# Row sums of x, centered projection rows and shifted score blocks moved between engines and DMA

**Trace summary.** The page is one execution under the profiler, slowest core; times in us unless marked ns, Lnnn a source line. Parts: engine busy times, 40 slices in busy tenths (PEclk is TensorE's granted clock), DMA queues, the critical chain, the costliest instruction groups (busy, mean ns, idle before and its releaser), DMA issues.

```text
span 4279.2 us, 78994 instructions; the slowest of 8 cores (4245.2 to 4279.2 us)
## 1 busy us (share of the span) xinstructions
PE 3988.6 (93%) x24600; PEld 2315.4 (54%) x24600; DVE 2743.5 (64%) x3764; ACT 2058.9 (48%) x3771; POOL 1485.9 (35%) x1459
## 2 busy tenths in 40 slices
PE   6998999999999796959999899999999998999998
PEld 3444444468888685847777544444444443444443
DVE  3454445547777574735566678878896997456654
ACT  2233333346666563622222367777777775222332
POOL 0001102114445444235555434333333332333452
PEclk9999999999999898979999999999999998999999
DMA  9367767455474643467877644453535343233324
GB/s 214 90 163 168 149 171 165 154 133 157 148 172 151 147 151 117 142 156 204 219 217 207 171 107 113 109 120 92 124 89 128 86 118 114 79 116 104 106 96 139
DMA packets 437639, 599.63 MB, mean 140 GB/s; under 512 B 24851, under 2 KB 315156, under 8 KB 424612
## 3 DMA queue, kind: packets, MB, share of 16 engines
q1 hardware_dynamic: 304452, 409.73, 30.1%
q0 software_dynamic: 109232, 134.52, 18.0%
q10 hardware_dynamic: 23552, 50.34, 3.6%
HBM read 525.42 MB, written 143.00 MB: 156 GB/s over the span
## 4 chain that ended last, share of the span: by engine, by line
PE 62%; DMA 19%; issue 6%; POOL 6%; DVE 4%; ACT 2%; SPq 1%; ACTq 0%; POOLq 0%; DVEq 0%
PE pO L2822 10%; DMA xstg<-x_fm 8%; PE pXb L2247 7%; PE pXa L2247 7%; DMA xacc<-x_fm 4%; PE pFb L659 4%; PE pFa L659 4%; PE pYb L2247 3%; PE pZ L2247 3%; PE pYa L2247 3%; POOL xacc L1445 3%; PE pQY L1093 2%; PE pQXb L1093 2%; PE pQXc L1093 2%; DMA ybf<-ybf_s 2%
## 5 line engine op out<-in xcount | busy, mean ns | idle before, releaser
L2822 PE MATMUL pO<-waoT,opr 128*128 128x512 bf16 x2048 | 511.6, 379 | 0.0
L2337 ACT ACTIVATE wst<-pXb,wrt 128x128 bf16<-128x128 f32 x576 | 381.1, 1035 | 155.1 <-PE pXb L2247 155.1
L2337 ACT ACTIVATE wst<-pXa,wrt 128x128 bf16<-128x128 f32 x576 | 380.8, 1034 | 149.9 <-PE pXa L2247 149.9
L1584 POOL TENSOR_TENSOR ysum<-ybf 128x1024 bf16<-128x1024 bf16 x96 | 207.9, 2166 | 700.5 <-PE pXb L2247 358.5
L2822 PEld LDWEIGHTS pO<-waoT,opr 128*128 128x128 bf16 x2048 | 198.2, 98 | 233.7 <-issue 7.7
L1843 ACT ACTIVATE asq<-rb 128x512 bf16<-128x512 f32 x128 | 74.4, 622 | 387.8 <-DVE rb L1936 365.5
L2664 POOL TENSOR_TENSOR psum_q<-psum_q,asq 128x512 f32<-128x512 f32 x112 | 136.3, 1217 | 296.4 <-ACT asq L2960 296.4
L1579 POOL TENSOR_TENSOR ysum<-ybf 128x1024 bf16<-128x1024 bf16 x96 | 222.4, 2317 | 32.1 <-DMA ybf<-ybf_s 31.3
L2960 ACT ACTIVATE asq<-a 128x512 bf16<-128x512 f32 x104 | 65.5, 630 | 321.6 <-DVE a L2889 321.6
L2420 DVE TENSOR_REDUCE acc<-wst 128x128 f32<-128x2048 bf16 x96 | 193.8, 2019 | 27.5 <-DVE wst L2414 27.5
L2420 DVE TENSOR_REDUCE accf<-wst 128x128 f32<-128x2048 bf16 x96 | 193.9, 2019 | 26.8 <-DVE wst L2414 26.8
(11 more groups left out here) (349 smaller groups left out, 9318.8 us busy)
## 6 DMA issues: line engine op xcount, KB each, us to landing
ybf<-ybf_s SPq DMA_DIRECT2D x96, 1024.0 KB, 6.3
xb<-xbf_s SPq DMA_DIRECT2D x46, 2048.0 KB, 9.4
rb<-x_fm SPq DMA_DIRECT2D x128, 256.0 KB, 4.2
y_s<-rb SPq DMA_DIRECT2D x128, 256.0 KB, 3.4
ys<-y_s SPq DMA_DIRECT2D x128, 256.0 KB, 2.8
z_fm<-a SPq DMA_DIRECT2D x52, 512.0 KB, 3.1
xstg<-x_fm POOLq DMA_DIRECT2D x144, 128.0 KB, 3.0
xbf_s<-xb SPq DMA_DIRECT2D x8, 2048.0 KB, 9.2
```

Source lines behind the costliest of these rows:

```text
L1584: e.tensor_tensor(ysum[:, 2, :, :], y_quarter(w, 0, 0), y_quarter(w, 1, 0), ALU.subtract).then_inc(s_yp, 1)
L2337: op = e.activation(dst[:, :, s0 + i], by_expert(src[:])[:, :, i], AF.Copy, scale=wrt[:, g, c + i:c + i + 1])
L2822: mm = e.matmul(pO2[:, n % 2, :], opr(ei)[:, k * 128:(k + 1) * 128], waoT(c)[:, ei, :], start=(ei == 0), stop=(ei == E - 1))
```

**Timings so far.**

- median of 3 runs: 4289.41 us (4284.91 to 4298.23)
- the profiled execution's own time: 4280.86 us
- span of its slowest core: 4279.2 us
- spans of its 8 cores: 4245.2 to 4279.2 us
- TensorE busy (matmul): 3988.6 us, 93% of the span
- VectorE, ScalarE, GpSimd busy: 2743.5, 2058.9, 1485.9 us

**Reference program.**

```python
# per batch element: x is 4096 tokens x 2048 features, float32
# layer 0, first half: linear attention, 16 heads of 128
Q = relu(x @ wq.T) / SCALE;  K = relu(x @ wk.T) / SCALE;  V = x @ wv.T;  U = silu(x @ wu.T)
KV = einsum('bhld,bhle->bhde', K, V);  O = einsum('bhld,bhde->bhle', Q, KV)
O = srms_norm(O) * U
x = layernorm(x + O @ wo.T)
# second half: routed attention with one head of 128 and 16 experts
w = routed softmax weights of (l2norm(x) @ l2norm(sim_matrix) - sigmoid(gates))
q, k, v = (sum over experts e of w[n, e] * (x @ proj[e]) for q_proj, k_proj, v_proj)
scores = where(causal, q @ k.T / sqrt(128), -1e9);  ao = softmax(scores) @ v
x = layernorm(x + sum over e of (w[n, e] * ao) @ o_proj[e])
```

**Modification.** Four things are changed.

- The sums of x: the host also hands over x by tokens (x_tm). For each of 32 blocks of 128 tokens, eight pieces (128 tokens by 256 features) are loaded onto the same tile, the last seven with an accumulating DMA; three tiles are in flight. ScalarE sums each tile's row into one column of xsumt, and later spreads the columns on a diagonal for the matmul that gives the mean. The loads are tied to the units: four pieces a unit in six of every ten units.
- The copy of the first mixing weights to bf16 in HBM is issued in four parts at units 20, 40, 50 and 80 of the Q and U stage, and no longer together after the sums of x.
- In the K and V stage GpSimd, and no longer ScalarE, centers the rows of oproj and wo.
- In attention, for blocks of 128 keys wholly below the diagonal, every second one gets its shift from VectorE (added in PSUM) in place of the second matmul. One more matmul and one copy for each 512 queries make the shift's tile.

```diff
+            def center_row(h):
+                e.wait_ge(s_os, 2 * h + 2)
+                if h > 0:
+                    e.wait_ge(s_opw, 16 * h)
+                e.tensor_scalar(opcb[:], opst[:],
+                                omean[:, h % E:h % E + 1], None,
+                                ALU.subtract).then_inc(s_oc, 1)
...
+                for h in range(NOC):
+                    if w == (3 * h + 19) // 2:
+                        center_row(h)
...
-                    e.wait_ge(s_os, 2 * h)
-                    if h > 1:
-                        e.wait_ge(s_opw, 16 * (h - 1))
-                    m = (h - 1) % E
-                    e.activation(opcb[:], opst[:], AF.Identity,
-                                 bias=omean[:, m:m + 1]).then_inc(s_oc, 1)
                     e.wait_ge(s_oc, h)
...
+        def x_diagonal(e, c):
+            for b in range(4):
+                dst = xsl if c else xacc
+                e.activation(dst[:, 128 * b:128 * b + 128], identf[:],
+                             AF.Copy, scale=xsumt[:, 4 * c + b:4 * c + b + 1]
+                             ).then_inc(s_xmc, 1)
...
+                for b in range(NT):
+                    if r == 10 * (b // 3) + 12 + b % 3:
+                        row_sum(e, b)
...
+                if r == NU - 4:
+                    e.wait_ge(s_xsm, NT)
+                    x_diagonal(e, 0)
...
+        def load_piece(e, q):
+            b, s = 3 * (q // 24) + q % 3, q // 3 % 8
+            if b >= NT:
+                return
+            src = x_tm[128 * b:128 * b + 128, 256 * s:256 * s + 256]
+            if s == 0:
+                if b >= 3:
+                    e.wait_ge(s_xsm, b - 2)
+                e.dma_start(x_rows(b), src).then_inc(s_xsg[b % 3], 16)
             else:
+                e.wait_ge(s_xsg[b % 3], 16 * (b // 3 * 8 + s))
+                e.dma_start(x_rows(b), src, accum_op=ALU.add
+                            ).then_inc(s_xsg[b % 3], 16)
+
+        def row_sum(e, b):
+            e.wait_ge(s_xsg[b % 3], 16 * (b // 3 * 8 + 8))
+            e.activation(x_rows(b), x_rows(b), AF.Copy,
+                         accum_out=xsumt[:, b:b + 1]).then_inc(s_xsm, 1)
...
-                if v == 1:
-                    stage_x(e, 0)
-                    stage_x(e, 1)
-                if v > 0:
-                    for q in range(10 * v - 10, min(10 * v, NXB)):
-                        sum_x(e, q)
-                if v == 27:
-                    for q in range(4):
-                        e.dma_start(
-                            wq0_s[:, 4 * q:4 * q + 4, :],
-                            fmap(pallh["pallq"])[:, 4 * q:4 * q + 4, 0:1024]
-                        ).then_inc(s_xss, 16)
+                if r >= 4 and (r - 4) % 10 < 6:
+                    e.wait_ge(s_p[4], KU + r)
+                    n = 24 * ((r - 4) // 10) + 4 * ((r - 4) % 10)
+                    for q in range(n, n + 4):
+                        load_piece(e, q)
+                if r in (20, 40, 50, 80):
+                    q = (20, 40, 50, 80).index(r)
+                    e.dma_start(
+                        wq0_s[:, 4 * q:4 * q + 4, :],
+                        fmap(pallh["pallq"])[:, 4 * q:4 * q + 4, 0:1024]
+                    ).then_inc(s_xss, 16)
...
+        def on_vector(T, kb):
+            return kb < 4 * T and kb % 2 == 1
...
+            def shift_bcast(T):
+                e.matmul(pM[:], ones128[:], m2[:], start=True,
+                         stop=True).then_inc(s_mt, 1)
...
-                mm = e.matmul(dst[:, q0:512], ones128[:], m2[:, q0:512],
-                              start=False, stop=(kb < 4 * T))
+                if not plain:
+                    mm = e.matmul(dst[:, q0:512], ones128[:],
+                                  m2[:, q0:512], start=False,
+                                  stop=(kb < 4 * T))
...
+            def shift_all(T):
+                e.wait_ge(s_mt, 2 * T + 1)
+                e.tensor_copy(shb[:], pM[:]).then_inc(s_hi, 1)
+
+            def shift(T, kb):
+                e.wait_ge(s_sT, c0(T) + kb + 1)
+                e.wait_ge(s_hi, hi0(T) + 3)
+                dst = pS[:, (4 * (T + 1) + kb) % 2, :]
+                e.tensor_tensor(dst, dst, shb[:],
+                                ALU.add).then_inc(s_shv, 1)
```

More of the change, by code:

```diff
@@ L35, in build_program @@
     x_fm = nc.dram_tensor("x_fm", [D, L], F32, kind="ExternalInput").ap()
+    x_tm = nc.dram_tensor("x_tm", [L, D], F32, kind="ExternalInput").ap()
     wT = {k: nc.dram_tensor(k, [D, D], F32, kind="ExternalInput").ap()
@@ L55, in build_program @@
                            kind="Internal").ap()
-    xsum_s = nc.dram_tensor("xsum_s", [8, 128, 512], F32,
-                            kind="Internal").ap()
     ev_s = nc.dram_tensor("ev_s", [8, 128, 512], F32, kind="Internal").ap()
@@ L135, in build_program @@
         rtk = at("rtk", [128, 4, 4])
+        xsumt = at("xsumt", [128, NT])
         ar0_off = top[0]
@@ L260, in build_program @@
         assert top[0] <= vtm_off
+        shb = at("shb", [128, 512], off=vtm_off + 8192)
+        assert top[0] <= top_off
         psum_p = at("psum_p", [128, 512], off=simn_off)
@@ L439, in build_program @@
         s_qo = sem("q_of_odd_head")
-        s_xsg = [sem(f"x_block_for_mean_staged{i}") for i in range(2)]
-        s_xsm = sem("x_block_summed")
-        s_xss = sem("x_sums_and_first_mix_weights_stored")
+        s_xsg = [sem(f"x_piece_for_mean_staged{i}") for i in range(3)]
+        s_xsm = sem("x_rows_summed")
         s_wsp = sem("wo_slot4_weight_sums")
+        s_xss = sem("first_mix_weights_stored")
         KU = 60
@@ L534, in po_kv @@
                 load_rows(1, 4 * g, 4, s_wp[g])
[L535 to L544, removed]
+            for w in range(KU):
+                for q in range(2, 8):
+                    if w == (2 if q == 2 else wino_of[last_use[q - 2]] + 2):
+                        load_x(q)
+                for gr in (2, 3):
+                    if w == wino_of[last_of[gr - 2]] + 2:
+                        wait_unit(e, last_of[gr - 2])
+                        for g in range(4):
+                            load_rows(gr, 2 * g, 2, s_wp[g])
+                            load_rows(gr, 8 + 2 * g, 2, s_wp[g])
+                if w == wino_of[last_of[2]] + 2:
+                    wait_unit(e, last_of[2])
+                    for i in range(4):
+                        load_slot(e, 0, i)
+                for h in range(NOC):
+                    if w == (3 * h + 19) // 2:
+                        center_row(h)
             for i in range(4):
@@ L865, in center @@
                                 osum[:, h % E:h % E + 1],
-                                -1.0 / D, None, ALU.mult
-                                ).then_inc(s_os, 1)
+                                1.0 / D, None, ALU.mult).then_inc(s_os, 1)
             def plain_v(t):
@@ L1011, in build_program @@
         s_xmp = sem("x_mean_on_all_rows")
-        s_xmc = sem("x_mean_copied")
-        s_lg = sem("logits_of_unit")
+        s_xmc = sem("x_mean_scalar_step")
+        s_lg = sem("squares_and_logits_of_unit")
         s_var = sem("mean_square_copied")
@@ L1111, in o_product @@
                 if x == 126:
-                    e.wait_ge(s_xmc, 1)
+                    e.wait_ge(s_xmc, 5)
                 e.matmul(pO[h % 2][:], KVb[:, 4 * (v // 8) + h, :],
@@ L1144, in pe_qu @@
                     e.wait_ge(s_const, 160)
-                    e.wait_ge(s_xsm, NXB)
+                    e.wait_ge(s_xmc, 4)
                     e.matmul(pOa[:], o1d[:], xacc[:], start=True,
@@ L1247, in ac_qu @@
                     copy_p5(r)
+                for b in range(NT):
+                    if r == 10 * (b // 3) + 12 + b % 3:
+                        row_sum(e, b)
                 if 1 <= r < NU:
                     copy_u3(r - 1)
-                if r == NU - 2:
+                if r == NU - 4:
+                    e.wait_ge(s_xsm, NT)
+                    x_diagonal(e, 0)
+                elif r == NU - 2:
                     e.wait_ge(s_xmp, 1)
@@ L1412, in ve_qu @@
             ve_wo(e, c22, clamp, scale, gate)
[L1414 to L1433, removed]
-            else:
[L1435 to L1449, removed]
-                            ).then_inc(s_xss, 16)
[L1451 to L1454, removed]
+        NXB = 8 * NT
@@ new lines, in x_rows @@
+        def x_rows(b):
+            return xstg[:] if b % 3 == 2 else \
+                xacc[:, 256 * (b % 3):256 * (b % 3) + 256]
+        def load_piece(e, q):
[7 more added lines that the diff above has]
+                e.dma_start(x_rows(b), src).then_inc(s_xsg[b % 3], 16)
+            else:
+                e.wait_ge(s_xsg[b % 3], 16 * (b // 3 * 8 + s))
+                e.dma_start(x_rows(b), src, accum_op=ALU.add
+                            ).then_inc(s_xsg[b % 3], 16)
@@ L1456, in po_qu @@
+        def row_sum(e, b):
+            e.wait_ge(s_xsg[b % 3], 16 * (b // 3 * 8 + 8))
+            e.activation(x_rows(b), x_rows(b), AF.Copy,
```

(85 more changed lines are left out.)

**Estimate beforehand.** TensorE, busy in 93% of the span, was taken to bound the kernel. Gains of 107 us (waits), 8 us (centering) and 5 us (attention) sum to 120 us; 3 us given back: 4172 us, between 4130 and 4225 us.

**Outcome.** Slower: a run takes 1.1% more time than it did.

The changed kernel took 4324.51 and 4344.51 us, beside 4283.96 to 4298.23 us for the kernel before. Their ratio is 1.0106 (95% interval 1.0055 to 1.0157): slower by about 1%, where a gain of 2.7% was forecast.

What follows compares the result with a forecast made beforehand.

Steps and rivals of the forecast that it cites:

- The move: K and V stage: ScalarE loses 63.8 us of centering, off TensorE's path except its waits for ScalarE's copies; gain 8 us.
- TensorE's waits of 67 us behind late weight slots: Q and U stage: with adds out of GpSimd's queue and three loads in flight, the whole 67 us goes.
- 6 us for the last sums of x: TensorE's wait of 6 us for the last sums goes too.
- the 73 us of the forecast: The waits of 67 us in the Q and U stage and 6 us for the last sums, both forecast gone.
- the term for the collision: Slots loading between accumulating pieces can hold ScalarE a little at its row sums; 3 us given back.
- 34 of its 42 us: Start of the wo stage: with the mixing-weight copy done early, TensorE's wait for centered x loses 34 us.
- the 8 us that the forecast left: Same wait for centered x: a slot load of some 8 us, GpSimd's four sums and the centering remain.
- Attention was to give 5 us: Attention: 56 matmuls go and 7 come, 10.6 us less; VectorE's shifts of 0.69 us give about half back.
- The strongest way to a slower kernel: Accumulating loads of 12 us and more make ScalarE wait at row sums, 11 times 30 us: about 4450 us; slower, 0.06.

**Why the prediction was wrong.**

The main cause of the loss is that the centering of the rows went from ScalarE to GpSimd. One row takes 5.7 us there in place of 2.0 us, and ScalarE, which takes its instructions in order, still had to wait for each row before it could issue its store. That held its copies, and TensorE behind them. With ScalarE centering again and all else as changed, the K and V stage went from 1012.1 back to 923.6 us and the kernel to 0.9868 of the kernel before; with the centering alone moved (and GpSimd's loads there tied to the units), the kernel before went to 4386.45 us, its K and V stage from 917.0 to 1016.5 us.

- *The move was forecast to free ScalarE of 63.8 us and to give 8 us.* This is the step that failed, in sign. It counted what ScalarE would no longer do and left its wait for the row in place. ScalarE was freed of 64 us of work and of 35 us of waiting in front of it, and stood 163 us longer before its copies (203.6 for 40.7 us). TensorE's waits for ScalarE in the stage went from 27 to 101 us (slowest cores). The time of the row on GpSimd was never put into the sum.
- *That GpSimd was otherwise nearly idle there was taken for no cost at all.* GpSimd's operation also slowed VectorE: a sum with two inputs in SBUF took 3.88 us beside it; in the kernel before, that sum takes 0.73 us in the mean. With ScalarE centering and work of the same size put on GpSimd with nobody waiting for it, the stage lost 26 us; the other 63 of the 88.5 us that ScalarE's centering gave back are ScalarE's wait, by difference. The page "SBUF — State Buffer" of the Trainium skill, in its section "SBUF: two separate sides", says that VectorE with two SBUF inputs and a GpSimd operation that reads SBUF share a pair of ports, and that the later one "fully blocks". The trace agrees in the main: the first sum of this kind after GpSimd had begun was held for about 3.2 us, though it ended 1.2 us before the end that the profile shows for GpSimd's operation.
- *A wait was priced at its own length.* After one wait of 3.88 us for ScalarE, eight matmuls took 3.57 us, the next eight of a product 2.97 us, and eight a few microseconds later 1.89 us; the granted clock was 1.00 before the wait, 0.50 (1.2 of 2.4 GHz) from 570 to 573 us, and 1.00 again from 576 us. From 300 to 900 us it was 0.92 in the kernel after and 0.97 in the kernel before (slowest cores). In the mean of the eight cores TensorE's waits from 130 us to the end of the stage grew by 66 us (38.8 to 105.1) and the stage by 95. The lower clock goes the right way to make up the rest; no run takes it apart.
- *TensorE's waits of 67 us behind late weight slots, and of 6 us for the last sums of x, were forecast to go.* They did go: they are no longer among TensorE's waits. But 54 us came back behind ScalarE, which was held at its row sums, and for that only 3 us had been set aside. Loads of x took 3.0 us before (median); a piece issued behind a slot's loads took 18.57 us, and the first row sum comes only three units after the last pieces. The stage gained 18 us. With the slot loads moved to units without pieces it gained 67 us (855.0 for 921.9 us), near the 73 us of the forecast. The mechanism was right, and the term for the collision was mis-sized by some 50 us.
- *At the start of the wo stage TensorE's wait for the centered x was to lose 34 of its 42 us.* The stage gained 24 us. The copy of the first mixing weights is out of the way, but TensorE still waited 21.6 us. GpSimd's timeline there has 4.3 us of issuing, 7.5 us until the slot landed, four sums of 2.1 us each, and the next issue and the centering: the 8 us that the forecast left cover the slot's load alone, and the sums and the issuing come on top.
- *Attention was to give 5 us, by 49 matmuls fewer and about half of that lost to VectorE's shifts.* It gave 4.5 us: in the mean of the cores TensorE was busy there for 8.2 us less (631.8 to 623.6) and idle for 3.7 us more (14.9 to 18.6). VectorE's 56 shifts took 0.698 us each.

The strongest way to a slower kernel had been seen in slow accumulating loads, at 12 us and more each. The pieces, seven of eight of them accumulating, landed in 4.2 us (median of those onto xacc); that way was not taken, except where pieces met the slots. Its price did not add up either: 11 times 30 us on top of 4172 us give 4502 us, not 4450.

The two repairs were not run together. If their gains add, ScalarE centering (4235.86 us) with the slot loads apart (43 us less for the kernel) would take about 4193 us; this is an estimate.

**What to carry to other kernels.**

When work moves off an engine that takes its instructions in order, the wait for its result must move off too; otherwise the engine is held for the new owner's time, here 5.7 in place of 2.0 us, 32 times. Price the operation on the engine that receives it before counting what the giver saves, and count what work on GpSimd does to VectorE's sums of two SBUF tiles, here 26 us. A chain of small dependent DMAs belongs in stretches of its queue where no large loads are issued: moving the two apart gave 49 us.

**What was not expected of the hardware.**

- GpSimd's tensor_scalar on 128x2048 (float32 to bfloat16, one scalar per row) took 5.7 us, ScalarE's activation on the same tile 2.0 us.
- VectorE's sum of two SBUF tiles of 128x1024 bf16 took 3.88 us beside GpSimd's operation, 0.73 us in the mean without it; a sum with one input in PSUM took 0.68 us while GpSimd's operation still ran.
- Pieces of 128 KB, seven of eight of them accumulating, landed in 4.2 us (median onto xacc; 4.6 us onto xstg), plain loads of that size in the kernel before in 3.0 us; one accumulating piece took 18.57 us on a queue that had just been given eight slot loads.
- Right after a wait of 3.88 us, eight of TensorE's matmuls took 3.57 us in place of 1.89 us, at a granted clock that fell from 1.00 to 0.50.
